# The causal mask of the attention scores: added by VectorE in PSUM in place of TensorE's mask passes, units 3 to 25

## The chip, the cores and the metric

One core of one Trainium2 chip. The time is that of the whole kernel on the device, in microseconds (us), the median of several runs. TensorE (PE) multiplies matrices into PSUM, an accumulator memory of eight banks; VectorE (DVE) and ScalarE (ACT) read PSUM and work on it; GpSimd (POOL) works on the other on-chip memory, SBUF; SyncE (SP) issues most transfers. Each engine runs its own instructions in order and waits on semaphores for the others.

## The reference

A transformer layer with attention and a mixture of experts side by side, on 2 batches of 512 tokens of 256 values:

```python
xn = layernorm(x)
# attention: 16 heads of 128, causal
logits = einsum('bthd,bThd->bhtT', q, k) * rsqrt(128)
logits = logits - 1e10 * (1 - mask)          # mask: i >= j
weights = softmax(logits)
attn = einsum('bhtT,bThd->bthd', weights, v) @ w_o + b_o
# experts: a shared one of 704, and the 4 best of 60 of 176
ffn = shared(xn) * sigmoid(xn @ shared_gate) + sum_e cw[:, e] * expert_e(xn)
out = x + attn + ffn
```

All products are computed at the accuracy of fp32: each operand is split into a high and a low part, and a product is three passes (high by low, low by high, high by high).

## The kernel before

The attention is cut into 32 units, one for each batch and head. The experts' tokens are sorted into 91 tiles of 128 rows. After a head part (normalisation, routing, the shared expert) the kernel runs steps: step u computes for several units at different stages, and for four expert tiles (s to s+3) in between. `run_steps` writes steps 0 to 7 out, runs steps 8 to 19 in a loop of three passes of four steps whose counts are held in registers, and writes out 20 to 32. Expert tiles run from step 2 to step 24 ("mixed" steps); after that only attention and the combination of the experts' results are left.

The order of the work is written by hand, as a list in `step` for each engine. On TensorE a mixed step u is: query and key of unit u+1 (`project`), the first tile's `tile_up`, `transposes` of unit u's probabilities, `turns` (turn_hidden of tile s, turn_tokens of tile s+2: transposes through bank 6), `tile_up` of s+1, `output` of unit u-1, `turns` of s+1, then the scores of unit u+1 for query blocks 0 and 1, `tile_up` of s+2, scores of block 2, `tile_down` of s+1, scores of block 3, `turns` of s+2, the values of unit u+2, `tile_up` of s+3, `weigh` of unit u with `tile_down` of s+2 in between, and `turns` of s+3.

Scores lie in banks 0 to 2 (`SCORES`): blocks 0 and 1 in bank 0, block 2 in bank 1, block 3 in bank 2. `scores` multiplies three passes for a block; then, for block 1 (over 256 columns, which are the diagonal blocks of 0 and 1), 2 and 3, it adds the mask with one more pass (line 666): the identity times `maskb`, a bf16 triangle of 0 and a large negative number. That pass ends the group and counts `a_s`.

VectorE's list around it: the low part of tile s+1's hidden values (line 1332) and of tile s+3's tokens (line 1339), the negated row maxima of blocks 0 and 1 (`largest_scores`, line 1249), `hidden` of tile s+2 (`sil` on line 1319, then `hid` on line 1324, which waits for it; TensorE's turn_hidden, line 757, waits for `hid`), the maxima of blocks 2 and 3, their scaling into `nmaxs` (line 1254), then low parts again, and `hidden` of s+3. ScalarE's exponentials (`exps`, line 923) wait for `nmaxs`; its tanh of tile s+3 (line 955), on which `hidden` of s+3 waits, is queued behind the first two of them. GpSimd subtracts the weights' high parts from them (lines 498 and 505) after ScalarE has made these (lines 983 and 991).

Of the kernel before, what the change touches and what calls it, by code (L numbers as in the profile page):

```python
# [18 lines left out]
ALU = mybir.AluOpType  # L19
# [3 lines left out]
P = 128  # L23
# [19 lines left out]
MIXED_END = 25  # L43
# [21 lines left out]
SCORES = ((0, 0, 2 * P, 2 * P), (1, 0, 0, 2 * P), (2, 1, 0, 3 * P), (3, 2, 0, 4 * P))  # L65
# [8 lines left out]
S_BANKS = (0, 1, 2)  # L74
# [6 lines left out]
def due(count):  # L81

    return not isinstance(count, int) or count > 0
# [21 lines left out]
def combined_before(u):  # L105

    if not isinstance(u, int):
        return 0
    return sum(len(ts) for step, ts in COMBINED_AT.items() if step < u) + (1 if u in COMBINED_AT else 0)


def in_mixed(u):
    return not isinstance(u, int) or u < MIXED_END


def layer_kernel(nc, x, w_qk, w_v, w_o, b_v, b_o, gates, se_up, se_down, w_up, w_down, out):
    with ExitStack() as ctx:
        def sb(name, shape, dt=F32):
            return ctx.enter_context(nc.sbuf_tensor(name, shape, dt))

        def sem(name):
            return ctx.enter_context(nc.semaphore(name))
# [7 lines left out]
        banks = [ctx.enter_context(nc.psum_tensor(f"bank{k}", [P, 512], F32)) for k in range(8)]  # L130
# [4 lines left out]
        maskb = sb("maskb", [P, P], BF16)  # L135
# [56 lines left out]
        qT_r = sb("qT_r", [P, 2, SEQ], F32R)  # L192
        kT_r = sb("kT_r", [P, 2, SEQ], F32R)
# [46 lines left out]
        def value(ap):  # L240

            return ap.bitcast(F32)
# [41 lines left out]
            sem("a_" + n) for n in ("q", "k", "v", "qh", "kh", "vh", "qs", "ks", "vs"))  # L284
        a_s, a_mx, a_max, a_exp, a_tp, a_pth, a_pt, a_pv, a_oth, a_ot = (
            sem("a_" + n) for n in ("s", "mx", "max", "exp", "tp", "pth", "pt", "pv", "oth", "ot"))
        a_rs, a_out, a_acc, pad_rdy = sem("a_rs"), sem("a_out"), sem("a_acc"), sem("pad_rdy")

        a_oth_act = sem("a_oth_act")
# [256 lines left out]
        def _(pe):  # L546
            def three(out_, stationary, moving, first=True, last=True):
                for m, (a, b) in enumerate(PASSES):
                    ins = pe.matmul(out_, stationary(a), moving(b), start=first and m == 0, stop=last and m == 2)  # L549
                return ins  # L550
# [5 lines left out]
            for n in range(2 * HC):  # L556
                c, g = n % HC, n // HC
                for m in range(4):
                    t = 4 * g + m
                    pe.wait_ge(xn_rdy, t + 1)  # L560
                    ins = pe.transpose(banks[4 + n][:, m * P:(m + 1) * P], xn[:, t, c * P:(c + 1) * P], ident[:, :])
# [3 lines left out]
            for t in range(TT):  # L565
                if t % 4 == 0:
                    pe.wait_ge(xnT_rdy, HC * (t // 4 + 1))
                for c in range(HC):
                    ins = pe.matmul(banks[3][:, t * 64:t * 64 + E + 1], xnT[:, c, t * P:(t + 1) * P],
                                    gates_sb[:, c, :], start=c == 0, stop=c == HC - 1)  # L570
# [82 lines left out]
            def scores(u, of):  # L653
                if 0 in of:
                    pe.wait_ge(a_qs, u + 1)
                    pe.wait_ge(a_ks, u + 1)
                for q, bank, at, keys in SCORES:
                    if q not in of:
                        continue
                    if due(u) and in_mixed(u - 1):  # L660
                        pe.wait_ge(a_pt, 3 * (u - 1) + 1 + bank)
                    three(banks[S_BANKS[bank]][:, at:at + keys], lambda a: qT_r[:, a, q * P:(q + 1) * P],
                          lambda a: kT_r[:, a, 0:keys], first=q != 1, last=False)
                    blocks = (0, 2, 1, 1)[q]
                    if blocks:
                        pe.matmul(banks[S_BANKS[bank]][:, at + q * P:at + (q + blocks) * P], identb[:, :],  # L666
                                  maskb[:, None, :].to_broadcast([P, blocks, P]), start=False, stop=True).then_inc(a_s, 1)

# [107 lines left out]
            def step(u, j, n):  # L776
# [23 lines left out]
                if following:  # L800
                    scores(u + 1, (0, 1))
                tile_up(n, s + 2)
                if following:
                    scores(u + 1, (2,))
                tile_down(n, s + 1)
                if following:
                    scores(u + 1, (3,))
# [283 lines left out]
        def _(dve):  # L1091
# [8 lines left out]
            for t in range(TT):  # L1100
                if t % (TT // 2) == 0:
                    dve.wait_ge(ld_x[t // (TT // 2)], 16)
                ins = dve.bn_stats(stats[:, t, :], acc[:, t, :])
            link(ins)
            for t in range(TT):
                ins = dve.bn_aggr(mv[:, t, :], stats[:, t, :])
# [136 lines left out]
                                         op0=ALU.add, op1=ALU.subtract).then_inc(done, 1)  # L1243

            def largest_scores(u, b, of):
                for q, bank, at, _ in SCORES:
                    if q in of:
                        dve.wait_ge(a_s, 3 * u + 1 + bank)
                        ins = dve.tensor_reduce(nmax[:, b, q:q + 1], banks[S_BANKS[bank]][:, at:at + (q + 1) * P],  # L1249
                                                AX.X, ALU.max, negate=True)  # L1250
                if of[-1] == QT - 1:
                    ins.then_inc(a_mx, 1)
                    dve.wait_ge(a_mx, u + 1)
                    dve.tensor_scalar(nmaxs[:, b, :], nmax[:, b, :], SCALE, None, ALU.mult).then_inc(a_max, 1)  # L1254
# [30 lines left out]
            def add_output(u, j, g):  # L1285
                if g == 0:
                    dve.wait_ge(a_rs, u + 1)
                    if due(u):
                        dve.wait_ge(a_acc, 2 * u)
                    else:  # L1290
                        dve.wait_ge(bias_add, TT)
                    if combined_before(u + 1):
                        dve.wait_ge(combined, TOPK * combined_before(u + 1))
                dve.wait_ge(a_out, 2 * u + 1 + g)
                for m in range(2):
                    q = 2 * g + m
                    to = acc[:, (j // 2) * QT + q, :]
                    ins = dve.scalar_tensor_tensor(out=to, in0=banks[(G0, G1)[g]][:, m * D:(m + 1) * D],  # L1298
                                                   scalar=rsum[:, j % 2, q:q + 1], in1=to,
                                                   op0=ALU.mult, op1=ALU.add)  # L1300
                ins.then_inc(a_acc, 1)
# [40 lines left out]
            def step(u, j, n):  # L1342
# [24 lines left out]
                if following:  # L1367
                    largest_scores(u + 1, (j + 1) % 2, (0, 1))
                hidden(n, s + 2)
                if following:  # L1370
                    largest_scores(u + 1, (j + 1) % 2, (2,))
                    largest_scores(u + 1, (j + 1) % 2, (3,))
# [54 lines left out]
            for a in (HI, LO):  # L1427
                ins = dve.memset(value(probT_r[:, a, PT_AT[3]:PT_AT[3] + P]), 0.0)
# [55 lines left out]
```

## Time and profile before

| | us |
|---|---|
| median of 3 runs (lowest, highest) | 675.42 (674.98, 675.64) |
| the profiled execution | 673.29 |
| its span, first to last instruction | 671.5 |
| busy: TensorE / VectorE / ScalarE / GpSimd | 630.9 / 478.1 / 421.3 / 414.3 |
| of the chain that ended last: TensorE | 73% |
| mask passes (line 666), 96 of them, busy | 24.2 |

A row of the timeline has a start, a duration, the engine, the line, the operation, what it writes and reads, the shape and a count; in brackets stands how long the engine had been idle and what released it. Rows of TensorE's passes overlap: a pass starts while the one before it drains, so the end (start and duration) of one group against the end of the next tells what it cost. PEld is TensorE's load of the stationary operand, which runs ahead of the passes.

### The profile page before, as it was taken

The page shows a single profiled execution, that of the slowest core. Times are in us where ns is not written, and L with a number is a line of the kernel's source. Part 1 is how long each engine was busy: PE and PEld are TensorE (multiplying, and loading weights), DVE is VectorE, ACT ScalarE, POOL GpSimd, SP SyncE. Part 2 cuts the span into 40 slices and gives each one's busy share as a digit, 9 for nine tenths or more (in the row PEclk, how much of TensorE's full clock was granted, in tenths as well). Part 3 has the DMA queues.
Part 4 walks back from the last instruction along what each step waited for, and adds up shares of the span by engine and source line. Part 5 has one row for each costly group of instructions (what it writes and reads, how often), then busy time and mean ns, then how long its engine had stood idle before and what let it go on. Part 6 is the DMA issues. An engine that isn't in the chain of part 4 may idle for free.

```text
span 671.5 us, 14095 instructions
## 1 busy us (share of the span) xinstructions
PE 630.9 (94%) x4189; PEld 568.9 (85%) x4189; DVE 478.1 (71%) x1114; ACT 421.3 (63%) x1053; POOL 414.3 (62%) x372
## 2 busy tenths in 40 slices
PE   6989887999999999999999999999999999966984
PEld 4878776999999999999999999999999998855874
DVE  5479665777777777777777777777777776766774
ACT  3533234777777777777777777777787775433341
POOL 3660676976667676776569766677767761655320
PEclk8799999999999999999999999999999999999898
DMA  4999934656665755556555565556556112112120
GB/s 172 262 360 332 301 126 154 196 162 206 177 184 159 212 169 162 173 178 199 169 184 169 155 200 171 169 178 191 174 164 185 48 64 67 53 55 63 42 77 33
DMA packets 73535, 109.02 MB, mean 162 GB/s; under 512 B 6401, under 2 KB 48321, under 8 KB 73481
## 3 DMA queue, kind: packets, MB, share of 16 engines
q1 hardware_dynamic: 70409, 99.97, 48.5%
q0 software_dynamic: 3072, 8.39, 4.0%
q8 instruction: 26, 0.43, 0.3%
q14 instruction: 28, 0.23, 0.1%
HBM read 79.24 MB, written 29.10 MB: 161 GB/s over the span
## 4 chain that ended last, share of the span: by engine, by line
PE 73%; SPq 8%; POOL 5%; DVE 4%; issue 3%; DMA 3%; ACT 2%; DVEq 0%; ACTq 0%; POOLq 0%
PE bank L549 62%; SPq L336 5%; POOL x_slots L486 5%; PE bank L682 4%; PE bank L757 3%; PE bank L768 3%; SPq L304 2%; DMA x_slots<-zeros 2%; DVE acc L1310 1%; PE bank L666 1%; DVE probT_r L1266 1%; DMA got<-y_slots,slot 1%; SPq L330 1%; POOL got L512 1%; DVE acc L1298 1%
## 5 line engine op out<-in xcount | busy, mean ns | idle before, releaser
L498 POOL TENSOR_TENSOR wup_r<-wup,wup_r 128x704 fp32r<-128x704 f32 x91 | 154.7, 1700 | 96.2 <-ACT wup_r L983 96.2
L505 POOL TENSOR_TENSOR wdn_r<-wdn,wdn_r 88x512 fp32r<-88x512 f32 x91 | 117.5, 1291 | 34.6 <-ACT wdn_r L991 34.4
L549 PE MATMUL bank<-xnT_r,wqk_r 128*128 128x512 f32 x384 | 102.8, 403 | 3.7 <-DVE v_r L1259 1.5
L549 PE MATMUL bank<-wup_r,xT_r 128*128 128x352 f32 x546 | 106.0, 329 | 0.0
L549 PEld LDWEIGHTS bank<-wup_r,xT_r 128*128 128x128 f32 x546 | 88.0, 189 | 2.2
L549 PEld LDWEIGHTS bank<-xnT_r,wqk_r 128*128 128x128 f32 x384 | 68.6, 188 | 18.9 <-issue 5.8
L923 ACT ACTIVATE prob<-bank,nmaxs 128x128 f32<-128x128 f32 (+3 forms) x128 | 67.0, 528 | 27.3 <-DVE nmaxs L1254 27.3
L549 PE MATMUL bank<-kT_r,qT_r 128*128 128x256 f32 (+2 forms) x384 | 81.4, 341 | 1.2 <-DVE probT_r L1266 1.2
L549 PE MATMUL bank<-wdn_r,hT_r 88*128 88x256 f32 x546 | 81.9, 286 | 0.0
L549 PEld LDWEIGHTS bank<-wdn_r,hT_r 88*128 88x128 f32 x546 | 74.6, 190 | 2.1
L549 PE MATMUL bank<-probT_r,v_r 128*128 128x256 f32 (+2 forms) x384 | 73.2, 331 | 2.6 <-DVE acc L1298 2.6
L983 ACT ACTIVATE wup_r<-wup 128x704 fp32r<-128x704 f32 x91 | 72.5, 798 | 3.7 <-issue 3.7
L549 PE MATMUL bank<-wo_r,oT_r 128*128 128x256 f32 x384 | 58.2, 290 | 13.1 <-DVE kT_r L1241 11.6
L1249 DVE TENSOR_REDUCE nmax<-bank 128x1 f32<-128x128 f32 (+3 forms) x128 | 58.4, 483 | 15.1 <-PE bank L666 14.7
L549 PEld LDWEIGHTS bank<-probT_r,v_r 128*128 128x128 f32 x384 | 61.5, 194 | 7.3 <-issue 2.8
L549 PEld LDWEIGHTS bank<-wo_r,oT_r 128*128 128x128 f32 x384 | 52.1, 195 | 14.5 <-DVE kT_r L1241 12.6
L1266 DVE TENSOR_TENSOR probT_r<-bank,probT_r 128x512 fp32r<-128x512 f32 (+1 forms) x96 | 53.6, 592 | 15.0 <-ACT probT_r L942 15.0
L549 PEld LDWEIGHTS bank<-kT_r,qT_r 128*128 128x128 f32 x384 | 59.6, 197 | 2.8 <-issue 1.4
L512 POOL DMA_INDIRECT got<-y_slots,slot x32 | 31.2, 975 | 46.9 <-DVE acc L1310 31.5
L1002 ACT ACTIVATE y_sb<-bank 128x256 f32<-128x256 f32 x91 | 34.9, 384 | 40.0 <-PE bank L549 39.0
L991 ACT ACTIVATE wdn_r<-wdn 88x512 fp32r<-88x512 f32 x91 | 56.5, 621 | 0.0
L549 PE MATMUL bank<-wv_r,xnT_r 128*128 128x256 f32 x384 | 54.3, 291 | 0.0
(147 smaller groups left out, 1191.8 us busy)
## 6 DMA issues: line engine op xcount, KB each, us to landing
wup<-w_up SPq DMA_DIRECT2D x91, 352.0 KB, 3.5
wdn<-w_down SPq DMA_DIRECT2D x91, 176.0 KB
x_t<-x_slots SPq DMA_DIRECT2D x45, 256.0 KB, 2.7
y_slots<-y_sb SPq DMA_DIRECT2D x45, 256.0 KB, 2.5
x_slots<-zeros SPq DMA_DIRECT2D x11, 768.0 KB, 8.0
wqk_in<-w_qk SPq DMA_DIRECT2D x16, 257.0 KB, 3.4
x_slots<-zeros SPq DMA_DIRECT2D x5, 640.0 KB, 8.1
wv_in<-w_v SPq DMA_DIRECT2D x8, 256.0 KB, 3.9
```

The source lines that it names most:

```text
L336: sp.dma_start(flat[:, rows, :], zeros[:, None, :].to_broadcast([P, count, D])).then_inc(zeroed, 16)
L486: pool.indirect_dma_start(out=x_slots[:, :], out_offset=bass.IndirectOffsetOnAxis(ap=slot[:, j, t:t + 1], axis=0), in_=xn[:, t, :], in_off ...
L498: pool.tensor_tensor(wup_r[:, LO, s % SPLITS, :], wup[:, s % RING, :], value(wup_r[:, HI, s % SPLITS, :]), ALU.subtract).then_inc(e_up, 1)
L505: pool.tensor_tensor(wdn_r[:, LO, s % SPLITS, :], wdn[:, s % RING, :], value(wdn_r[:, HI, s % SPLITS, :]), ALU.subtract).then_inc(e_dn, 1)
L512: pool.indirect_dma_start(out=got[:, j, :], out_offset=None, in_=y_slots[:, :], in_offset=bass.IndirectOffsetOnAxis(ap=slot[:, j, t:t + 1] ...
L549: ins = pe.matmul(out_, stationary(a), moving(b), start=first and m == 0, stop=last and m == 2)
L923: ins = act.activation(prob[:, P_AT[q]:P_AT[q] + keys], banks[S_BANKS[bank]][:, at:at + keys], ACT.Exp, bias=nmaxs[:, b, q:q + 1], scale=S ...
L983: act.activation(wup_r[:, HI, s % SPLITS, :], wup[:, s % RING, :], ACT.Copy).then_inc(e_uph, 1)
L991: act.activation(wdn_r[:, HI, s % SPLITS, :], wdn[:, s % RING, :], ACT.Copy).then_inc(e_dnh, 1)
L1002: act.activation(y_sb[:, k, :], banks[Y_BANK][:, (s % 2) * D:(s % 2 + 1) * D], ACT.Copy).then_inc(e_yc, 1)
L1249: ins = dve.tensor_reduce(nmax[:, b, q:q + 1], banks[S_BANKS[bank]][:, at:at + (q + 1) * P], AX.X, ALU.max, negate=True)
L1266: dve.tensor_tensor(probT_r[:, LO, to:to + cols], banks[bank][:, 0:cols], value(probT_r[:, HI, to:to + cols]), ALU.subtract).then_inc(a_pt, 1)
```

## The change

For units 3 to 25 the mask pass of line 666 is left out, and the scores' own last pass ends the group and counts `a_s`. VectorE's `largest_scores` adds the mask in place: one `tensor_tensor` over 256 columns ahead of the maxima of blocks 0 and 1, one over 128 columns ahead of the maximum of block 2, and one ahead of that of block 3, each reading the scores from PSUM and `maskb` from SBUF and writing PSUM. Each add waits for `a_s` and counts a new semaphore, `a_masked`, and each maximum of these units waits for that count as well as for `a_s`. Units 0 to 2 and 26 to 31 keep the pass.

```diff
+def masked_by_vector(u):
+    return not isinstance(u, int) or 2 < u <= MIXED_END
...
+        a_masked = sem("a_masked")
...
-                    three(banks[S_BANKS[bank]][:, at:at + keys], lambda a: qT_r[:, a, q * P:(q + 1) * P],
-                          lambda a: kT_r[:, a, 0:keys], first=q != 1, last=False)
+
+                    ins = three(banks[S_BANKS[bank]][:, at:at + keys], lambda a: qT_r[:, a, q * P:(q + 1) * P],
+                                lambda a: kT_r[:, a, 0:keys], first=q != 1, last=masked_by_vector(u) and q != 0)
                     blocks = (0, 2, 1, 1)[q]
-                    if blocks:
+                    if masked_by_vector(u):
+                        if blocks:
+                            ins.then_inc(a_s, 1)
+                    elif blocks:
                         pe.matmul(banks[S_BANKS[bank]][:, at + q * P:at + (q + blocks) * P], identb[:, :],
                                   maskb[:, None, :].to_broadcast([P, blocks, P]), start=False, stop=True).then_inc(a_s, 1)
...
             def largest_scores(u, b, of):
+                if masked_by_vector(u):
+                    for q in of:
+                        blocks = (0, 2, 1, 1)[q]
+                        if blocks:
+                            _, bank, at, _ = SCORES[q]
+                            dve.wait_ge(a_s, 3 * u + 1 + bank)
+                            diagonal = banks[S_BANKS[bank]][:, at + q * P:at + (q + blocks) * P].rearrange(
+                                "p (r n) -> p r n", r=blocks)
+                            dve.tensor_tensor(diagonal, diagonal, maskb[:, None, :].to_broadcast([P, blocks, P]),
+                                              ALU.add).then_inc(a_masked, 1)
                 for q, bank, at, _ in SCORES:
                     if q in of:
+                        if masked_by_vector(u):
+                            dve.wait_ge(a_masked, 3 * (u - 3) + 1 + bank)
                         dve.wait_ge(a_s, 3 * u + 1 + bank)
```

## Rows read from the trace of the kernel before

**Rows 1.** Stretches, one unrolled and one loop step: busy us per engine, clock, DMA.
```profile
132.95:152.48 19.53, 19.53 (x140) 18.23 (x139) 15.00 (x35) 14.78 (x38) 13.99 (x13) 1.00 0.61 183
270.05:289.74 19.69, 19.61 (x140) 18.24 (x139) 14.56 (x35) 14.88 (x38) 15.60 (x14) 1.00 0.58 170
```

**Rows 2.** Timeline of TensorE, unrolled step: start us, us, engine, line, operation.
```profile
147.47 0.42 PE L757 MATMUL bank<-ident,hid 128*88 128x128 f32 x2
...
147.86 0.95 PE L549 MATMUL bank<-kT_r,qT_r 128*128 128x256 f32 x6
...
148.70 1.22 PE L549 MATMUL bank<-wup_r,xT_r 128*128 128x352 f32 x6
149.76 0.69 PE L549 MATMUL bank<-kT_r,qT_r 128*128 128x384 f32 x3
150.28 0.23 PE L666 MATMUL bank<-maskb,identb 128*128 128x128 bf16 x1
150.32 0.96 PE L549 MATMUL bank<-wdn_r,hT_r 88*128 88x256 f32 x6
151.12 0.86 PE L549 MATMUL bank<-kT_r,qT_r 128*128 128x512 f32 x3
...
151.88 0.38 PE L757 MATMUL bank<-ident,hid 128*88 128x128 f32 x2
152.10 0.38 PE L768 MATMUL bank<-ident,x_t 128*128 128x128 f32 x2
152.24 1.67 PE L549 MATMUL bank<-wv_r,xnT_r 128*128 128x256 f32 x12
153.75 1.11 PE L549 MATMUL bank<-wup_r,xT_r 128*128 128x352 f32 x6
```

**Rows 3.** Timeline of VectorE, the same unrolled step.
```profile
147.07 0.34 DVE L1324 SCALAR_TENSOR_TENSOR hid<-sil,bank 128x176 f32<-128x176 f32 x1
...
149.29 0.41 DVE L1339 TENSOR_TENSOR xT_r<-bank,xT_r 128x256 fp32r<-128x256 f32 x1
149.62 0.61 DVE L1249 TENSOR_REDUCE nmax<-bank 128x1 f32<-128x128 f32 x2
150.30 0.34 DVE L1319 SCALAR_TENSOR_TENSOR sil<-sil,bank 128x176 f32<-128x176 f32 x1
150.75 0.34 DVE L1324 SCALAR_TENSOR_TENSOR hid<-sil,bank 128x176 f32<-128x176 f32 x1
```

**Rows 4.** Timeline of TensorE's loads for turn_hidden, a loop step: tiles s+1, s+2, s+3.
```profile
284.71 0.17 PEld L757 LDWEIGHTS bank<-ident,hid 128*88 128x88 f32 x2 [0.26 <-issue]
...
289.08 0.18 PEld L757 LDWEIGHTS bank<-ident,hid 128*88 128x88 f32 x2
...
294.52 0.23 PEld L757 LDWEIGHTS bank<-ident,hid 128*88 128x88 f32 x2
```

**Rows 5.** Timeline of VectorE, the same loop step.
```profile
284.16 0.34 DVE L1324 SCALAR_TENSOR_TENSOR hid<-sil,bank 128x176 f32<-128x176 f32 x1
...
286.75 0.61 DVE L1249 TENSOR_REDUCE nmax<-bank 128x1 f32<-128x128 f32 x2
287.56 0.34 DVE L1319 SCALAR_TENSOR_TENSOR sil<-sil,bank 128x176 f32<-128x176 f32 x1 [0.20 <-ACT sil L955]
288.00 0.34 DVE L1324 SCALAR_TENSOR_TENSOR hid<-sil,bank 128x176 f32<-128x176 f32 x1
...
289.34 0.69 DVE L1249 TENSOR_REDUCE nmax<-bank 128x1 f32<-128x512 f32 x1 [0.53 <-PE bank L666]
290.06 0.80 DVE L1254 TENSOR_SCALAR nmaxs<-nmax 128x4 f32<-128x4 f32 x1
...
293.71 0.34 DVE L1324 SCALAR_TENSOR_TENSOR hid<-sil,bank 128x176 f32<-128x176 f32 x1
```

**Rows 6.** Timeline of GpSimd, the same loop step.
```profile
289.55 1.29 POOL L505 TENSOR_TENSOR wdn_r<-wdn,wdn_r 88x512 fp32r<-88x512 f32 x1 [0.73 <-ACT wdn_r L991]
```

**Rows 7.** One line of the kernel, `nmaxs`: duration ns min/median/max, first and last start, forms.
```profile
L1254 DVE TENSOR_SCALAR nmaxs<-nmax x32: 169/803/1184, 83.1 to 652.5; 128x4 f32<-128x4 f32 x32
```

## The prediction

> **What bounds the kernel now.** I read the stretches first. A step (one pass of the loop over heads) takes 19.53 us where the code is unrolled, and TensorE is busy for 19.53 of it; it takes 19.69 us in the register loop, with 19.61 busy, the clock at 1.00 (of its two levels the upper, 2.4 GHz), VectorE busy for about 15 [rows 1]. So TensorE paces the steps; the reader should ask where it waits at all, and for whom. In the unrolled step, read from its timeline, one group of passes runs into the next [rows 2]. In the loop there is one hole: the load for turn_hidden(s+1) stands 0.26 us idle [rows 4], and it starts 0.21 after VectorE's `hid` (284.16 + 0.34 = 284.50) [rows 5]. So VectorE is already late for one of its deliveries and may become so for the next; this is what the sum has to follow. The third view is therefore VectorE's own order around the maxima [rows 3, 5].
>
> **What goes: three mask passes a unit.** Their durations overlap with what follows, so I price them by ends in the unrolled step [rows 2], each against the same group without a mask.
> - Tile_up behind the first mask ends at 149.92, 1.11 after the end of the scores before it (148.81). The tile_up at 153.75 ends 0.95 after its predecessor's end (154.86 less 153.91). The mask costs 0.14 to 0.16; I take 0.14, as ends are rounded.
> - Tile_down behind the second ends 0.83 after the scores' end (151.28 less 150.45). Twelve passes of the same width take 1.43 (153.91 less 152.48), so six take 0.71 and the mask 0.12.
> - Turn_hidden behind the third ends 0.28 after the scores (152.26 less 151.98); the next pair of turns takes 0.22 (152.48 less 152.26). The mask costs 0.06.
>
> Together 0.32 us a unit. Units 3 to 25 are 23; a unit's scores run in the step before it, so 11 lie in unrolled steps (2 to 7, 20 to 24) and 12 in the loop (8 to 19). The ceiling is 23 x 0.32 = 7.4 us. Nothing else on TensorE is removed; 27 masks stay (units 0 to 2 and 26 to 31).
> On this the Trainium skill gives another price ("TensorE: Matmul & The Clock Gate", "Back-to-back issue gap": columns over 2.4 GHz and 2.5 ns, as an estimate 0.11 + 0.06 + 0.06 = 0.22 us a unit). The ends above say 0.32, and I keep them; by the page the ceiling would be 5.1.
>
> **What comes: three adds in VectorE's queue, each ahead of a maximum that waits for it.** No row shows VectorE writing PSUM, so the add's price is bounded. The nearest row in width and operands (one from PSUM, one from SBUF, 256 columns) takes 0.41 [rows 3]; the 512-wide maximum takes 0.69 [rows 5], as far up as I go; nothing suggests less than 0.41, and an instruction more cannot be a gain on VectorE by itself. I take 0.41 for the 256 columns, and 0.27 for 128 (half of 0.69 less 0.41 is 0.14 per 128 columns). The added wait on `a_masked` also costs. Instructions without one overlap: the maximum at 149.62 starts 0.08 before xT_r (149.29 + 0.41) ends. `hid`, which waits for `sil` on the same engine, starts 0.11 after its end (150.30 + 0.34, then 150.75) [rows 3]; in the loop 0.10 (287.56 + 0.34, then 288.00) [rows 5]. So unrolled 0.11. In the loop two counts are made from a register for each maximum; handing `hid` to TensorE takes 0.15 longer there (0.21, against 0.06 from 147.41 to 147.47 [rows 2, 3]). The gap then lies between 0.10 and 0.26; I take 0.18.
> The Trainium skill says of such chains that a semaphore costs nothing extra ("VectorE: DVE Perf Modes", "The DRAIN you can't avoid"). The rows differ, by 0.19 between -0.08 and 0.11; by that rule the adds would cost VectorE only their own time, which is a rival below.
>
> **Where the first add lies on the path.** It is queued ahead of the maxima of q 0 and 1, and behind these wait `sil` and `hid` of tile s+2, for which TensorE waits at turn_hidden(s+2).
> - Unrolled: q 0 started at 149.62 and `sil` at 150.30, 0.68 later [rows 3]. Now add, gap, 0.20 (second maximum behind the first, 0.61 less 0.41) and 0.33 (149.29 to 149.62, the pitch of a 256-wide instruction) come first: a shift of 0.41 + 0.11 + 0.53 - 0.68 = 0.37. `hid` ended at 151.09, so it can be taken at 151.09 + 0.37 + 0.06 = 151.52. TensorE comes there at 151.88 - 0.32 = 151.56 [rows 2]. Covered by 0.04: the step gains the whole 0.32. Without the cover a step changes by add + gap - 0.88.
> - Loop: q 0 at 286.75, `sil` at 287.56 after 0.20 idle for ScalarE's tanh [rows 5], which now comes earlier by the first mask. Shift 0.41 + 0.18 + 0.53 - 0.81 = 0.31; `hid` ended at 288.34, so the load can start at 288.34 + 0.31 + 0.21 = 288.86, against 289.08 - 0.32 = 288.76 [rows 4]. A stall of 0.10 takes the place of part of the masks; the step gains 0.22. In general it changes by add + gap - 0.81. Where VectorE has no such idle ahead of `sil` (0.68 in place of 0.81, as in the unrolled rows), 0.13 is lost besides; I allow for that in three of the twelve.
>
> **The other two adds** delay only the maxima of q 2 and 3. Ahead of the last maximum VectorE idled 0.53 for the third mask [rows 5], and two times 0.27 + 0.18 less this, with the shift of 0.31 and some hundredths of pitch, starts `nmaxs` at 290.68 in place of 290.06. That instruction took 0.80 and ended at 290.86, 0.02 after GpSimd's subtraction (289.55 + 1.29 = 290.84) [rows 6]; its shortest is 0.17 and its middle 0.80 for four elements [rows 7]. I read this as waiting for GpSimd. GpSimd's subtraction follows TensorE through ScalarE, so it ends 0.25 earlier (two masks), at 290.59; `nmaxs` then takes 0.17 and ends at 290.85, as before. Behind it stand ScalarE's exponentials and its tanh of tile s+3, then `hid` at 293.71, taken by TensorE at 294.52 where it could be at 294.05 + 0.21 = 294.26: cover 0.26 [rows 4, 5]. TensorE comes 0.22 earlier: covered. Query_high waits for the count that the adds don't delay. Loads and stores on SP hang on TensorE's pace and cost nothing.
>
> **Sum.** 11 x 0.32 = 3.5, 9 x 0.22 + 3 x 0.09 = 2.3, together 5.8 us. The profiled execution took 673.29 (span 671.5, 1.8 around it), so it would take 667.5; the median of the runs is 2.1 above it, 675.42, and gives 669.6.
>
> **Rivals.**
> 1. Full gain: the gap is as small as an instruction's overlap, and no stall appears in the loop. For it: VectorE is busy for only 15 of 19.5 us [rows 1]. Against: the order, not the busy share, sets `hid`. 675.42 - 7.4 = 668.0.
> 2. The masks are worth 0.22 a unit, as the page has it; the loop still gives its 2.3. Against it stand the ends of [rows 2]. 675.42 - 11 x 0.22 - 2.3 = 670.7.
> 3. Dear adds: the write to PSUM lifts the 256-wide add to 0.60, about two thirds of the way to 0.69. Unrolled -0.17 a step, loop -0.03: 1.9 + 0.4 = 2.3, and 673.1. No row excludes it. At 0.69 the two kinds of step cancel, and the time stays.
> 4. Slower: `nmaxs` keeps its 0.80. Then in the loop the maxima come 0.62 late, TensorE 0.22 early, and turn_hidden(s+3) stalls 0.58 beyond its cover of 0.26, so that the step loses 0.36; unrolled, 0.52 late and 0.32 early, with a cover of 0.41 (0.15 more for the faster hand-over), it loses 0.11. 12 x 0.36 + 11 x 0.11 = 5.5, and 680.9. It decides from 0.26 of lateness between the two engines. Against it: the end within 0.02 of GpSimd's [rows 6] and the 0.17 [rows 7].
>
> **How the numbers follow.** Forecast 57% (668.0 to 671.5 by the gap's bounds), full gain 12%, cheap masks 8%, dear adds 14%, slower 9%. The range takes in the first four with their ends, 667.7 to 674.1. A measurement here tells apart about 0.2%, 1.35 us. Faster: the first four but for the part of the dear adds that ends near 0.69, 0.84; the same 0.08, from that part and a weak form of the last; slower 0.08.
>
> **What would show it.** Unrolled steps of 19.21 us and loop steps near 19.47; adds of about 0.41 and 0.27; `hid` of tile s+2 some 0.3 later against the adds' neighbours, and in the loop a hole of about 0.1 at its turn; `nmaxs` near 0.17; no new hole at turn_hidden(s+3). Adds above 0.6, or a hole at turn_hidden(s+3), would make the forecast wrong; so would a TensorE group that keeps its length without its mask.

## The result, and the profile after

| | before | after |
|---|---|---|
| first comparison: median us (lowest, highest; runs) | 675.53 (674.98, 676.00; 4) | 666.83 (666.80, 668.58; 4) |
| its ratio, 95% interval | | 0.9878 (0.9860 to 0.9896) |
| second comparison, same kernels | 673.79 (671.98, 677.71; 17) | 667.86 (666.51, 668.37; 6) |
| its ratio, 95% interval | | 0.9911 (0.9885 to 0.9938) |
| profiled execution, its span | 673.29, 671.5 | 666.82, 665.1 |

The forecast was 669.6 with 667.7 to 674.1, so faster was right, and the first measured median lies 0.9 below the range; the second, 667.86, lies just inside it. The two comparisons themselves are 2.8 us apart in what the change brings (8.7 and 5.9), which has to be explained along with the rest. Where the span goes, in the view by stretches: head (up to the second of the mixed steps), the 22 mixed steps that follow, tail. Columns are the stretch, its length, busy time of TensorE, of its loads, of VectorE, ScalarE and GpSimd with counts, the clock, DMA share and GB/s. Before:

```profile
0.00:138.19 138.19, 122.32 (x717) 102.13 (x718) 90.80 (x223) 62.03 (x133) 79.74 (x91) 0.94 0.74 237
138.19:568.57 430.38, 428.85 (x3004) 399.28 (x3002) 318.91 (x744) 322.46 (x828) 295.29 (x238) 1.00 0.54 164
568.57:671.50 102.93, 79.78 (x474) 67.47 (x472) 68.37 (x148) 36.83 (x95) 39.29 (x44) 0.93 0.19 56
```

After, with one unrolled and one loop step as [rows 1] has them:

```profile
0.00:139.32 139.32, 121.47 (x714) 100.99 (x715) 91.20 (x226) 61.69 (x132) 79.40 (x91) 0.95 0.73 235
139.32:562.74 423.42, 422.11 (x2937) 398.91 (x2936) 325.74 (x810) 323.06 (x828) 295.82 (x238) 1.00 0.55 167
562.74:665.10 102.36, 80.33 (x474) 68.07 (x472) 68.43 (x148) 36.98 (x95) 39.30 (x44) 0.93 0.19 56
158.54:177.74 19.20, 19.20 (x137) 18.20 (x136) 14.87 (x38) 14.88 (x40) 12.96 (x11) 1.00 0.61 185
274.35:293.73 19.38, 19.29 (x137) 18.19 (x136) 14.93 (x38) 14.83 (x40) 15.34 (x14) 1.00 0.56 175
```

The steps give 6.96 us (430.38 less 423.42). In this pair of profiles the head is 1.1 longer and the tail 0.6 shorter; the change touches one unit's scores in the head (unit 3's, in the first mixed step) and nothing in the tail. An unrolled step goes from 19.53 to 19.20 and this loop step from 19.69 to 19.38: the loop gains almost as much as the rest. VectorE is busier by 6.8, and the clock in the steps is the same 1.00.

TensorE's timeline in a loop step, behind each place where a mask stood ([rows 2] has the same groups before, in an unrolled step):

```profile
283.81 0.39 PE L766 MATMUL bank<-ident,hid 128*88 128x128 f32 x2
...
284.18 0.97 PE L554 MATMUL bank<-kT_r,qT_r 128*128 128x256 f32 x6
284.99 1.12 PE L554 MATMUL bank<-wup_r,xT_r 128*128 128x352 f32 x6
285.95 0.70 PE L554 MATMUL bank<-kT_r,qT_r 128*128 128x384 f32 x3
286.48 0.87 PE L554 MATMUL bank<-wdn_r,hT_r 88*128 88x256 f32 x6
287.19 0.86 PE L554 MATMUL bank<-kT_r,qT_r 128*128 128x512 f32 x3
287.89 0.38 PE L766 MATMUL bank<-ident,hid 128*88 128x128 f32 x2
```

Tile_up now ends 0.96 after the scores (286.11 less 285.15; with the mask, in [rows 2], 1.11), tile_down 0.70 (287.35 less 286.65; there 0.83), turn_hidden 0.22 (288.27 less 288.05; there 0.28). In a loop step before the change the same three readings were 1.09, 0.83 and 0.29. The last of these says that there is no hole at turn_hidden of tile s+2. VectorE's timeline in the same step, to be held against [rows 5]:

```profile
285.48 0.41 DVE L1360 TENSOR_TENSOR xT_r<-bank,xT_r 128x256 fp32r<-128x256 f32 x1
285.81 0.42 DVE L1263 TENSOR_TENSOR bank<-bank,maskb 128x256 f32<-128x256 f32 x1
286.26 0.62 DVE L1270 TENSOR_REDUCE nmax<-bank 128x1 f32<-128x128 f32 x2
286.80 0.33 DVE L1340 SCALAR_TENSOR_TENSOR sil<-sil,bank 128x176 f32<-128x176 f32 x1
287.24 0.34 DVE L1345 SCALAR_TENSOR_TENSOR hid<-sil,bank 128x176 f32<-128x176 f32 x1
287.50 0.29 DVE L1263 TENSOR_TENSOR bank<-bank,maskb 128x128 f32<-128x128 f32 x1
...
288.62 0.69 DVE L1270 TENSOR_REDUCE nmax<-bank 128x1 f32<-128x512 f32 x1
289.35 0.34 DVE L1275 TENSOR_SCALAR nmaxs<-nmax 128x4 f32<-128x4 f32 x1
```

The add takes 0.42, the narrow ones 0.29. The maximum starts at 286.26, 0.03 after the add ends (286.23), not 0.18. From the add to `sil` it is 0.99; before it was 0.81 from the maximum to `sil`: a shift of 0.18. `nmaxs` has shrunk from 0.80 to 0.34 and ends at 289.69. GpSimd's subtraction in that step ends at 289.66:

```profile
288.37 1.29 POOL L510 TENSOR_TENSOR wdn_r<-wdn,wdn_r 88x512 fp32r<-88x512 f32 x1 [0.46 <-ACT wdn_r L1000]
```

TensorE's loads for turn_hidden, as [rows 4]: tile s+1 still waits 0.26, s+2 has hardly any cover left (the load stands idle for 0.21, and the passes just follow on), and s+3 does not wait.

```profile
283.77 0.17 PEld L766 LDWEIGHTS bank<-ident,hid 128*88 128x88 f32 x2 [0.26 <-issue]
287.82 0.19 PEld L766 LDWEIGHTS bank<-ident,hid 128*88 128x88 f32 x2 [0.21 <-issue]
293.27 0.23 PEld L766 LDWEIGHTS bank<-ident,hid 128*88 128x88 f32 x2
```

Over the whole kernel, the adds and `nmaxs` by line (duration in ns, shortest, middle, longest; [rows 7] has `nmaxs` before):

```profile
L1263 DVE TENSOR_TENSOR bank<-bank,maskb x69: 286/293/422, 131.2 to 558.8; 128x128 f32<-128x128 f32 x46, 128x256 f32<-128x256 f32 x23
L1275 DVE TENSOR_SCALAR nmaxs<-nmax x32: 169/200/1260, 83.4 to 647.1; 128x4 f32<-128x4 f32 x32
```

### The profile page after: what moved, and what is told of

It is laid out like the page before. It is cut to its first block, busy times and chain, and to the rows that moved or that the text cites. A ratio compares the mean times of both kernels' runs of the same rounds, so it can differ in the third digit from the quotient of the medians.

```text
span 665.1 us, 14136 instructions
## 1 busy us (share of the span) xinstructions
PE 623.9 (94%) x4120; PEld 568.0 (85%) x4120; DVE 485.4 (73%) x1183; ACT 421.7 (63%) x1053; POOL 414.5 (62%) x372
## 4 chain that ended last, share of the span: by engine, by line
PE 72%; SPq 9%; POOL 5%; DVE 5%; issue 4%; DMA 3%; ACT 2%; DVEq 0%; ACTq 0%; POOLq 0%
PE bank L554 62%; POOL x_slots L491 5%; SPq L341 5%; PE bank L691 4%; PE bank L766 3%; PE bank L777 3%; SPq L309 2%; DMA x_slots<-zeros 2%; DVE acc L1331 1%; DVE acc L1319 1%; SPq L335 1%; DMA got<-y_slots,slot 1%; ACT prob L932 1%; POOL got L517 1%; DVE kT_r L1250 0%
## 5 line engine op out<-in xcount | busy, mean ns | idle before, releaser
L554 PE MATMUL bank<-wup_r,xT_r 128*128 128x352 f32 x546 | 104.1, 326 | 0.0
L554 PE MATMUL bank<-wdn_r,hT_r 88*128 88x256 f32 x546 | 79.9, 282 | 0.0
L554 PE MATMUL bank<-probT_r,v_r 128*128 128x256 f32 (+2 forms) x384 | 71.2, 324 | 1.1 <-DVE acc L1319 1.1
L554 PEld LDWEIGHTS bank<-probT_r,v_r 128*128 128x128 f32 x384 | 60.0, 190 | 5.6 <-issue 1.2
```

## The experiments

**The two kernels again.** Theory 1 has the whole gain in the steps; its rival has part of it in head or tail. Both kernels unchanged.

> The changed kernel again, for a narrower interval and a second profile. Theory 1: the steps alone carry the gain, 23 times 0.30 = 6.9 us, and what the first comparison showed beyond that (8.7 between the medians, 6.4 between the two profiled spans) lies in single executions of head and tail; then this profile has the steps at 19.21 and 19.4 us again, and head and tail differ by a microsecond or so from the first. Theory 2: the change also shortens head or tail by some 1.8 us; then they come out shorter than those of the kernel before in this profile too, and the medians differ by 8.5 to 9 again.

> The kernel before, unchanged, for a second profile. Theory 1: steps of 19.53 and 19.69 us as in the first; head and tail together differ from the first profile's by up to 2 us, as the first profiled execution (673.29) lies 2.2 below the median (675.53). Theory 2: head and tail as in the first.

Stretches of the changed kernel in its second profile, then of the kernel before in its second:

```profile
0.00:138.76 138.76, 119.55 (x715) 99.00 (x715) 91.59 (x226) 61.70 (x132) 79.78 (x91) 0.96 0.74 236
138.76:562.18 423.42, 422.14 (x2938) 398.85 (x2937) 326.00 (x810) 322.48 (x828) 295.76 (x238) 1.00 0.55 167
562.18:665.90 103.72, 80.23 (x474) 67.88 (x472) 68.56 (x148) 36.83 (x95) 39.30 (x44) 0.91 0.18 55
```

```profile
0.00:140.26 140.26, 120.85 (x717) 100.79 (x718) 88.10 (x223) 62.34 (x133) 80.66 (x91) 0.94 0.73 233
140.26:570.81 430.55, 428.85 (x3003) 399.29 (x3002) 319.01 (x744) 322.42 (x828) 295.37 (x238) 1.00 0.54 164
570.81:674.30 103.49, 80.25 (x474) 67.89 (x472) 68.44 (x148) 36.83 (x95) 39.25 (x44) 0.91 0.19 55
```

The steps repeat to 0.2 us (423.42 and 423.42; 430.38 and 430.55). The head of one and the same kernel came out at 138.19 and 140.26, the tail of one and the same at 102.36 and 103.72. Head and tail together were 241.12 and 243.75 before, 241.68 and 242.48 after: scatter, and no gain that stands out of it. Theory 1 holds: 7.0 us are in the steps, and what the medians show above or below that (8.7, 5.9) is the scatter of head and tail. Over the four comparisons on record the kernel before has a median of 674.15 (43 runs) and the changed one 667.33 (10 runs), 6.8 apart. What sets the scatter wasn't tried. From here the steps' stretch is the measure for small differences.

**The masks with nothing in their place.** The three passes are gone for units 3 to 25, and no mask is added there (their attention is not causal).

```diff
-                            dve.tensor_tensor(diagonal, diagonal, maskb[:, None, :].to_broadcast([P, blocks, P]),
-                                              ALU.add).then_inc(a_masked, 1)
...
-                            dve.wait_ge(a_masked, 3 * (u - 3) + 1 + bank)
```

> The changed kernel without VectorE's adds and the wait for them: no mask at all for units 3 to 25 (their attention is not causal). It shows what the masks are worth on TensorE with nothing in their place. If the adds are covered in every step, as the trace of the changed kernel reads: within 1 us of the changed kernel, steps 19.21 and 19.4. If they cost 0.1 us in the loop's steps, as the forecast had it: 1.2 us faster than the changed kernel.

Its ratio was 0.9897 (0.9870 to 0.9923), 666.97 us. The stretch of its steps:

```profile
139.46:562.95 423.49, 421.85 (x2938) 399.13 (x2936) 319.56 (x744) 322.36 (x828) 295.28 (x238) 1.00 0.55 167
```

423.49 against 423.42 with the adds. Step by step (from the start of one step's first `project` pass to that of the next), two small things cancel in this. Without the adds the first step behind the loop is 0.36 longer (19.57 against 19.21), and the other 21 steps together are 0.29 shorter. The loop's steps take 19.40 in the mean, against 19.41 with the adds. So the adds cost the loop about 0.01 us a step, and the change brings nearly all that the passes were worth. In the step behind the loop VectorE stands idle in the kernels without adds, for nothing that the profile shows (the kernel before, then this run):

```profile
479.45 0.42 DVE L1332 TENSOR_TENSOR hT_r<-bank,hT_r 88x256 fp32r<-88x256 f32 x1 [0.29 <-issue]
475.44 0.42 DVE L1341 TENSOR_TENSOR hT_r<-bank,hT_r 88x256 fp32r<-88x256 f32 x1 [0.29 <-issue]
```

TensorE then waits there for `hid` of tile s+1. The changed kernel has no such idle time at that place. What causes it isn't shown.

**The adds without the gain.** TensorE masks as before, and VectorE masks again.

```diff
-                                lambda a: kT_r[:, a, 0:keys], first=q != 1, last=masked_by_vector(u) and q != 0)
+                                lambda a: kT_r[:, a, 0:keys], first=q != 1, last=False)
                     blocks = (0, 2, 1, 1)[q]
-                    if masked_by_vector(u):
-                        if blocks:
-                            ins.then_inc(a_s, 1)
-                    elif blocks:
+                    if blocks:
```

> TensorE keeps its three mask passes and VectorE adds the mask as well (twice masked, the same result): the adds' price alone. By the cover read from the kernel before (0.55 us ahead of turn_hidden of tile s+2, a shift of 0.16 in the loop and 0.29 unrolled): no change, steps 19.53 and 19.69, within 1 us of the kernel before. The rival, that adds on VectorE cost TensorE time wherever they stand: 0.1 to 0.3 a step, 2 to 7 us slower than before.

674.59 us, ratio 1.0009 (0.9990 to 1.0028), and the steps:

```profile
139.03:569.24 430.21, 428.91 (x3004) 399.24 (x3002) 331.34 (x810) 322.83 (x828) 295.06 (x238) 1.00 0.54 164
```

VectorE has 12.4 us more work in this stretch than before, and the steps are not longer. So an add costs next to nothing by being there. Where it could cost is in making `hid` late, which the next run tries.

**How much cover is left.** The first add of each unit is made twice.

```diff
+                            if q == 1:
+                                dve.tensor_tensor(diagonal, diagonal, maskb[:, None, :].to_broadcast([P, blocks, P]),
+                                                  ALU.add).then_inc(a_twice, 1)
+                                dve.wait_ge(a_twice, u - 2)
                             dve.tensor_tensor(diagonal, diagonal, maskb[:, None, :].to_broadcast([P, blocks, P]),
```

> The changed kernel with the first add of each unit (256 columns) made twice, one waiting for the other; the result is the same. By the cover read from the changed kernel at turn_hidden of tile s+2 (0.11 us unrolled; in the loop 0.05 in most steps, none in three) one more add of 0.42 and its wait of 0.03 is 0.34 too long unrolled and 0.40 or more in the loop: steps of about 19.55 and 19.8, 8 us slower than the changed kernel, about the kernel before or 1 us slower. If VectorE had room in the order (busy 15 of 19 us): steps stay at 19.21 and 19.4.

676.69 us, ratio 1.0043 (1.0029 to 1.0057): slower than before the change. VectorE's and TensorE's loads' timelines in a loop step:

```profile
287.19 0.42 DVE L1264 TENSOR_TENSOR bank<-bank,maskb 128x256 f32<-128x256 f32 x1
287.64 0.43 DVE L1267 TENSOR_TENSOR bank<-bank,maskb 128x256 f32<-128x256 f32 x1
288.11 0.62 DVE L1274 TENSOR_REDUCE nmax<-bank 128x1 f32<-128x128 f32 x2
...
289.09 0.34 DVE L1349 SCALAR_TENSOR_TENSOR hid<-sil,bank 128x176 f32<-128x176 f32 x1
```

```profile
289.64 0.16 PEld L766 LDWEIGHTS bank<-ident,hid 128*88 128x88 f32 x2 [0.66 <-issue]
```

```profile
137.94:570.43 432.49, 426.19 (x2937) 397.45 (x2936) 334.11 (x832) 323.16 (x828) 295.79 (x238) 1.00 0.53 163
```

One more add (0.45 from start to start) makes the steps 9.07 us longer, 0.41 each: nearly all of it lands on TensorE, at the turn that the forecast had named. `hid` ends at 289.43 and its load starts 0.21 later. This shows the place, and that hardly any cover is left there (0.45 less 0.41). The forecast had the changed kernel's loop steps 0.10 beyond that point; they stop just short of it.

**Why `nmaxs` took 0.80.** First, in the kernel before, an instruction with two inputs in place of one:

```diff
-                    dve.tensor_scalar(nmaxs[:, b, :], nmax[:, b, :], SCALE, None, ALU.mult).then_inc(a_max, 1)
+                    dve.scalar_tensor_tensor(out=nmaxs[:, b, :], in0=nmax[:, b, :], scalar=SCALE - 1.0, in1=nmax[:, b, :],
+                                             op0=ALU.mult, op1=ALU.add).then_inc(a_max, 1)
```

> The kernel before, its nmaxs computed by an instruction with two tensor inputs (nmax times SCALE - 1, plus nmax) in place of one. Theory: the one-input form waits for GpSimd's running instruction, the two-input form does not; then it takes about 0.17 us in every step in place of 0.80, the chain to the exponentials is 0.6 shorter and the steps keep 19.53 and 19.69, as its end had cover. Rival: four elements behind the last maximum take 0.80 for another reason (the wait for the count counted into it); then 0.80 stays.

```profile
L1254 DVE SCALAR_TENSOR_TENSOR nmaxs<-nmax x32: 161/798/1274, 84.2 to 653.3; 128x4 f32<-128x4 f32 x32
```

The row is that of the line, and 0.80 stays: the expectation was wrong, as the form does not matter, and the run leaves the cause open. Then, again in the kernel before, GpSimd's subtraction in two halves:

```diff
-                    pool.tensor_tensor(wdn_r[:, LO, s % SPLITS, :], wdn[:, s % RING, :],
-                                       value(wdn_r[:, HI, s % SPLITS, :]), ALU.subtract).then_inc(e_dn, 1)
+                    for at in (0, D):
+                        ins = pool.tensor_tensor(wdn_r[:, LO, s % SPLITS, at:at + D], wdn[:, s % RING, at:at + D],
+                                                 value(wdn_r[:, HI, s % SPLITS, at:at + D]), ALU.subtract)
+                    ins.then_inc(e_dn, 1)
```

> The kernel before, GpSimd's subtraction of the second weights made in two instructions of 256 columns in place of one of 512. If nmaxs waits for GpSimd's running instruction: it ends with the first half, and takes about 0.17 to 0.3 us in the steps in place of 0.80. If the 0.80 has another cause: 0.80 stays. The steps keep 19.53 and 19.69 by either.

```profile
L1256 DVE TENSOR_SCALAR nmaxs<-nmax x32: 170/247/1300, 84.0 to 651.6; 128x4 f32<-128x4 f32 x32
```

The middle falls from 0.80 to 0.25 with nothing changed on VectorE. In a loop step, `nmaxs` and the first half:

```profile
288.92 0.25 DVE L1256 TENSOR_SCALAR nmaxs<-nmax 128x4 f32<-128x4 f32 x1
288.40 0.74 POOL L506 TENSOR_TENSOR wdn_r<-wdn,wdn_r 88x256 fp32r<-88x256 f32 x1 [0.30 <-ACT wdn_r L993]
```

`nmaxs` ends at 289.17, 0.03 after the first half (289.14), as it ended 0.02 after the whole in [rows 5] and [rows 6]. So it waits for the instruction that GpSimd is in. The steps took 430.38, as before: the delay had cover, as was expected.

**The gap behind the add.** The two waits of each maximum in the other order:

```diff
-                        if masked_by_vector(u):
-                            dve.wait_ge(a_masked, 3 * (u - 3) + 1 + bank)
                         dve.wait_ge(a_s, 3 * u + 1 + bank)
+                        if masked_by_vector(u):
+                            dve.wait_ge(a_masked, 3 * (u - 3) + 1 + bank)
```

> The changed kernel with the two waits of each maximum in the other order in the code: first the scores' count, then the add's. In the changed kernel the maximum carries the add's count itself and starts 0.03 us after the add; the scores' count is waited for apart, ahead of it. If which of the two is carried follows the order: the gap becomes about 0.10, as between sil and hid, 0.07 more ahead of hidden of tile s+2; unrolled covered (19.21), in the loop 0.03 to 0.08 a step, 0.4 to 1 us in all. By the forecast's gap of 0.18: 0.15 a step in the loop, 1.8 us. If the order makes no difference: 0.03 and no change.

VectorE's timeline in a loop step, and the stretch of the steps:

```profile
284.87 0.42 DVE L1263 TENSOR_TENSOR bank<-bank,maskb 128x256 f32<-128x256 f32 x1
285.39 0.62 DVE L1270 TENSOR_REDUCE nmax<-bank 128x1 f32<-128x128 f32 x2
```

```profile
138.48:562.47 423.99, 422.43 (x2937) 398.06 (x2936) 324.69 (x810) 323.00 (x828) 295.34 (x238) 1.00 0.55 166
```

The gap grows from 0.03 to 0.10 (285.29, then 285.39), and the steps by 0.57 us, of which 0.23 in the loop's twelve and 0.28 in the second step behind it. The whole-kernel time (ratio 0.9888, 0.9850 to 0.9927) can't tell that. So the order of the two waits sets the gap; which of them the instruction carries itself, no row shows. This gap is the term that the forecast had set at 0.11 unrolled and 0.18 in the loop.

**What is left, and a faster version.** Moving the reciprocal of the sums, an instruction of 0.08 us of pitch, behind `hidden` of tile s+2:

```diff
                     weights_low(u, 2)
-                    one_over_sums(u, j)
                 hidden(n, s + 1)
...
                 hidden(n, s + 2)
+                if now:
+                    one_over_sums(u, j)
```

> The changed kernel with VectorE's reciprocal of the sums (0.08 us of pitch) moved behind hidden of tile s+2. It stands ahead of hidden of s+1, for which TensorE still waits 0.11 us unrolled and 0.26 in the loop. If VectorE's order sets that wait: 0.08 a step, 19.13 and 19.32, 1.9 us in 23 steps. If ScalarE's tanh sets it: nothing.

665.59 us, ratio 0.9872 (0.9851 to 0.9894); the steps:

```profile
139.64:561.71 422.07, 421.48 (x2938) 398.86 (x2937) 325.22 (x810) 322.43 (x828) 295.20 (x238) 1.00 0.55 167
```

1.35 us less in 22 steps, 0.06 each of the 0.08: VectorE's order does set this much of the hole at s+1, whose load now stands idle for 0.20 in a loop step in place of 0.26. With more taken out of the way of both turns:

```diff
-                up_high(n, s + 4)
                 tanh(n, s + 1)
+                up_high(n, s + 4)
...
-                    weights_low(u, 2)
-                    one_over_sums(u, j)
                 hidden(n, s + 1)
+                if now:
+                    weights_low(u, 2)
...
-                    largest_scores(u + 1, (j + 1) % 2, (0, 1))
+                    add_masks(u + 1, (0, 1))
                 hidden(n, s + 2)
+                if now:
+                    one_over_sums(u, j)
                 if following:
+                    largest_scores(u + 1, (j + 1) % 2, (0, 1))
+                    add_masks(u + 1, (2,))
                     largest_scores(u + 1, (j + 1) % 2, (2,))
+                    add_masks(u + 1, (3,))
                     largest_scores(u + 1, (j + 1) % 2, (3,))
```

> The changed kernel with the reciprocal moved as before, the low part of the third group of weights behind hidden of s+1, the maxima of blocks 0 and 1 behind hidden of s+2 (their add stays ahead), and on ScalarE tanh of s+1 ahead of the weights' high part. If TensorE's holes at turn_hidden are all that is left above its own passes: no hole there, steps of 19.10 and 19.14, 4 us faster than the changed kernel. If another wait takes their place (the last maxima, a later tanh): less than 2 us.

661.07 us, ratio 0.9812 (0.9796 to 0.9828). All steps, then an unrolled and a loop one:

```profile
137.24:555.82 418.58, 418.58 (x2937) 399.23 (x2936) 323.31 (x810) 322.51 (x828) 294.28 (x238) 1.00 0.56 169
156.35:175.45 19.10, 19.10 (x137) 18.22 (x136) 14.80 (x38) 14.88 (x40) 12.92 (x11) 1.00 0.63 185
270.99:290.09 19.10, 19.10 (x137) 18.22 (x136) 14.70 (x38) 14.70 (x39) 15.30 (x14) 1.00 0.59 176
```

TensorE is busy for the whole stretch, 418.58 of 418.58, and both kinds of step take 19.10: no hole is left. The steps are 4.84 us shorter than the change alone makes them. This is the fastest version here. The four moves were made together, so what each is worth isn't shown, but for the reciprocal's 1.35.

## Why the prediction was right or wrong

- **The masks' price: right.** 0.32 a unit by ends; after, 0.15, 0.13 and 0.06 fall out behind the three places, and with nothing in their place unrolled steps are 0.32 shorter and loop steps 0.30. So rival 2 falls. The price of the Trainium skill ("TensorE: Matmul & The Clock Gate", "Back-to-back issue gap"), 0.22, goes by the section's formula for a single pass, of which the section itself says that it counts too little at small widths; the 0.32 agrees with that.
- **The adds' price: right.** Taken at 0.41 and 0.27, measured 0.42 and 0.29; writing PSUM takes VectorE 0.01 more than the SBUF write of the nearest row. Rival 3 falls.
- **The gap: wrong, and this is the step of the sum that failed.** "The gap then lies between 0.10 and 0.26; I take 0.18." It was 0.03, in the loop and out of it. A row for it stood in [rows 5]: the last maximum ends at 290.03 and `nmaxs`, which waits for its count alone, starts at 290.06. I took the bounds from `hid`, which has two waits; the run with the other order shows that two waits give 0.03 or 0.10. With 0.03, and 0.42 for the add, the forecast's own formula for the loop (add + gap - 0.81) gives -0.36, more than the masks' 0.32: no stall takes their place, and the 0.32 is gained whole. In the three steps without idle time ahead of `sil` it gives -0.23. Together 9 x 0.32 and 3 x 0.23 are 3.6 us; measured were 3.5, or 0.29 a step (their mean went from 19.70 to 19.41), where the forecast had 0.22 and 0.09, or 2.3. In the loop this is the outcome of rival 1, with a gap that is small but no overlap.
- **The place: right.** TensorE meets the shift at turn_hidden of tile s+2, whose load now stands idle without a hole; the add made twice turns 0.45 us on VectorE there into 0.41 on TensorE.
- **The unrolled steps: right.** 19.21 forecast, 19.20 read. The step behind the loop is a case of its own: 19.90 before, 19.21 after, 19.57 without passes and adds, 19.53 with both. So 0.37 of its gain goes with the adds and not with the masks, where the forecast held that "an instruction more cannot be a gain on VectorE by itself". It makes up for the one masked step that lies in the head, whose 0.32 the scatter hides: that the unrolled steps brought 3.4 in the 22 steps, close to the forecast's 3.5, is in part luck.
- **`nmaxs` and turn_hidden(s+3): right in the main.** Forecast 0.17 in place of 0.80, read 0.34, and 0.20 in the middle of all, with the end 0.03 after GpSimd's; no hole at s+3. In the loop step it starts 0.31 before GpSimd's end and not 0.09 after it, as the gaps ahead of it are smaller too. Rival 4 falls, and the halves on GpSimd show the reason.
- **The base: too high, by the scatter of a few runs.** "The median of the runs is 2.1 above it, 675.42": three runs stood for the kernel. The four comparisons on record have 675.53, 673.79, 673.71 and 674.64 for it, and single runs from 671.98 to 677.71, so three runs don't fix it to the 0.2% that the forecast counted on. 675.42 less the steps' 7.0 is 668.4. Of the 2.8 us between 669.6 and 666.83, then, 1.2 are the loop's gap and 1.6 are scatter, of the base and of head and tail. The range took in bounds for every term of the kernel and none for this one. That the first median fell outside the range and the second did not is within this scatter; the loop's term was too small for both.
- **On the Trainium skill's rule of the semaphore that costs nothing** ("VectorE: DVE Perf Modes", "The DRAIN you can't avoid"): the traces still differ, as an instruction that waits for the one before it starts 0.03 or 0.10 after its end, and one that does not 0.08 ahead of it. But at 0.03 the wait is nearer to that rule than to the forecast's 0.18, and so is the time.

## What to carry to other kernels

Moving work to an engine with idle time costs what it delays, so follow it to the next delivery that the bound engine takes and compare the shift with the cover there; here three adds were all but free and a fourth cost nearly its whole length. For a wait between two instructions of one engine, look for a row with the same number of waits, and where there are two, try both orders: here the wait that ends last was better listed first. Cut the span into stretches that repeat (here to 0.2 us) and judge small changes there, as the rest may scatter by a good part of the change. Then compare step by step, as two equal sums can hide two effects that cancel.

## What the runs showed of the hardware that was not expected

- An operation of VectorE on four elements of SBUF waits for GpSimd's running instruction with one tensor input as with two (0.80 in the middle with either), and ends 0.01 to 0.04 after it in 22 steps of the kernel before. The adds of the mask, with one input from PSUM, don't: 22 of the 23 wide ones and 37 of the 46 narrow ones ran beside a GpSimd instruction, all in 0.42 and 0.29.
- The order of a maximum's two waits set how soon it started behind the add: 0.03 us with the wait that ends last listed first, 0.10 with it listed last.
- In the first step behind the loop VectorE stood idle for 0.29 us without a wait that the profile shows, in the kernels without adds, and not in the changed kernel. The cause is open.
- Head and tail of the same program differed by up to 2.1 and 1.4 us between two profiles, while its 22 mixed steps repeated to 0.2.
